# Work of the first graph block moved into the QKV stage, and a bias add moved into the main loop

**Trace summary.** The page is one execution under the profiler, slowest core; times in us unless marked ns, Lnnn a source line. Parts: engine busy times, 40 slices in busy tenths (PEclk is TensorE's granted clock), DMA queues, the critical chain, the costliest instruction groups (busy, mean ns, idle before and its releaser), DMA issues.

```text
span 593.9 us, 13385 instructions
## 1 busy us (share of the span) xinstructions
PE 535.5 (90%) x4332; PEld 424.0 (71%) x4332; DVE 457.9 (77%) x1207; ACT 214.6 (36%) x630; POOL 210.6 (35%) x286
## 2 busy tenths in 40 slices
PE   1799995379999999999999999999999977799995
PEld 0466764257788777787777877778887765688884
DVE  4686575978799999899998999989989987365302
ACT  0457764223344333443323433234332321321230
POOL 1887883921232222322323223232232213401502
PEclk9999998579999999999999999999999999799999
DMA  8732244002311101111010110101101001400300
GB/s 252 237 97 73 78 135 127 23 29 76 104 45 55 54 29 44 36 53 53 26 47 32 53 53 26 53 27 53 53 26 42 28 26 34 124 0 19 98 8 35
DMA packets 29561, 36.58 MB, mean 62 GB/s; under 512 B 3480, under 2 KB 24805, under 8 KB 29402
## 3 DMA queue, kind: packets, MB, share of 16 engines
q1 hardware_dynamic: 26298, 29.90, 15.4%
q0 software_dynamic: 2128, 5.22, 2.9%
q10 hardware_dynamic: 1104, 1.06, 0.6%
HBM read 21.83 MB, written 14.32 MB: 61 GB/s over the span
## 4 chain that ended last, share of the span: by engine, by line
issue 41%; PE 19%; DVE 17%; POOL 15%; ACT 4%; DMA 3%; POOLq 1%; DVEq 1%; SPq 0%; ACTq 0%
PE bank L1441 6%; PE bank L1452 5%; DVE oh L863 4%; POOL rs L539 3%; POOL xb L541 3%; POOL x1b L562 2%; POOL gxb L548 2%; POOL rs L558 2%; DVE hid L789 2%; PE bank L1406 2%; DMA xn<-in_x 2%; POOL e L448 1%; POOL rs L545 1%; DVE xb L952 1%; ACT oh L607 1%
## 5 line engine op out<-in xcount | busy, mean ns | idle before, releaser
L863 DVE TENSOR_TENSOR oh<-iota_n,blk 128x1024 f16<-128x1024 f16 x320 | 177.6, 611 | 2.3 <-ACT blk L634 1.3
L1406 PE MATMUL bank<-xn,adj 128*128 128x512 f16 x400 | 90.8, 382 | 0.0
L644 ACT ACTIVATE adj<-bank 128x320 f16<-128x320 f32 x160 | 62.2, 443 | 75.0 <-PE bank L1282 74.9
L1317 PE MATMUL bank<-x1t,w 128*128 128x128 f32 x640 | 77.0, 278 | 0.6 <-ACT x1t L658 0.5
L1327 PE MATMUL bank<-w,hid 128*128 128x256 f32 x320 | 77.1, 384 | 0.0
L1282 PE MATMUL bank<-oh 128*128 128x80 f16 x1280 | 62.3, 206 | 14.0 <-DVE oh L863 13.7
L1317 PEld LDWEIGHTS bank<-x1t,w 128*128 128x128 f32 x640 | 73.0, 192 | 2.0 <-ACT x1t L658 0.7
L1282 PEld LDWEIGHTS bank<-oh 128*128 128x128 f16 x1280 | 57.2, 102 | 22.8 <-DVE oh L863 10.7
L1406 PEld LDWEIGHTS bank<-xn,adj 128*128 128x128 f16 x400 | 39.4, 99 | 45.9 <-issue 1.3
L1327 PEld LDWEIGHTS bank<-w,hid 128*128 128x128 f32 x320 | 57.8, 190 | 6.2
L539 POOL TENSOR_TENSOR rs<-ves,minus_half 128x1 f32<-128x1 f32 x20 | 17.9, 895 | 115.5 <-DVE ves L894 115.5
(11 more groups left out here) (200 smaller groups left out, 910.9 us busy)
## 6 DMA issues: line engine op xcount, KB each, us to landing
xq_d<-hid SPq DMA_DIRECT2D x40, 128.0 KB, 1.7
io<-xq_d SPq DMA_DIRECT2D x40, 128.0 KB, 2.2
xb_d<-xb SPq DMA_DIRECT2D x20, 256.0 KB, 2.1
io<-in_x SPq DMA_DIRECT2D x19, 128.0 KB, 2.1
out<-xb SPq DMA_DIRECT2D x19, 128.0 KB, 1.9
w<-in_w SPq DMA_DIRECT2D x2, 1024.0 KB, 5.5
f<-in_f SPq DMA_DIRECT2D x2, 1024.0 KB, 7.3
xn<-in_x SPq DMA_DIRECT2D x3, 640.0 KB, 11.8
```

Source lines behind the costliest of these rows:

```text
L644: A.activation(adj[:, a.par, :, w * WPU * W:(w + 1) * WPU * W], pW[w % 2][:, 0:WPU * KEYS].rearrange("p (d c) -> p c d", c=NT), ACT.Copy). ...
L863: i = V.tensor_tensor(oh[:, w % OH, :, :].rearrange("p e (m r) -> p e m r", r=DUP), iota_n[:, 0:n].rearrange("p (m r) -> p m r", r=DUP).un ...
L1317: i = T.matmul(pH[m // 4][:, (m % 4) * P:(m % 4 + 1) * P], w_sb[:, k, m * P:(m + 1) * P], xt[:, k, :], start=(k == 0), stop=(k == DK - 1))
L1406: i = T.matmul(pG[:, :], adj[:, a.par, c, :], xn16[:, c, :], start=(c == 0), stop=(c == NT - 1))
```

**Old kernel.**

- median of 3 runs: 594.92 us (593.76 to 595.58)
- profiled execution: 595.68 us, span 593.9 us
- PE busy: 535.5 us (90%)
- DVE busy: 457.9 us (77%)
- ACT busy: 214.6 us (36%)
- POOL busy: 210.6 us (35%)
- mean granted clock of PE: 0.966 of full

**Task.**

```python
xn = layernorm(x)
# graph: mean over incoming edges, two linear maps
aggr = segment_sum(xn[src], dst) / maximum(count(dst), 1)
gnn = aggr @ W_l.T + xn @ W_r.T + b_r
# linear attention, 8 heads, phi(t) = t + 1 if t > 0 else exp(t)
q, k, v = phi(xn @ Wq + bq), phi(xn @ Wk + bk), xn @ Wv + bv
out = (q . (k^T v)) / (q . sum(k) + 1e-6) @ Wo + bo
h = layernorm(xn + out); mix = layernorm(h + relu(h @ W1 + b1) @ W2 + b2)
x = x + gnn + mix
# routed part: the 1249 rows with the highest weight
y = layernorm(x); w = y @ wr + br
x = x + y + scatter(w * (gelu(y @ f1 + b1) @ f2 + b2))
```

**Patch.** The edge keys are made in smaller pieces, one per QKV step; the flag, the transposes of the keys, the copies into columns, the one-hots of block 0, its windows and its adjacency follow in later QKV steps, through one PSUM bank (pE). To free it, the two accumulators of k^T v share one bank, which a matmul of zeros opens. In the loop, block 0 skips the one-hots and windows, and its head products come after its aggregation. POOL adds the attention bias for one block per step in the loop, where one loop over all blocks stood before it. The QKV loops of SP, ACT and DVE are unrolled. Two weight loads are issued in earlier steps, and the one-hot buffers lie over the edge buffers.

```diff
+FIND = 12
+UNIT0 = 17
...
+def after_first(t):
+
+    return t.j is not None or t.n > 0
...
-            weights = {2: (wo, w_o), 3: (wl, w_l), 4: (wrr, w_r), NT - 1: (w1, w_1), NT: (w2, w_2)}
+            weights = {4: (wo, w_o), 6: (wl, w_l), 8: (wrr, w_r), 10: (w1, w_1), 13: (w2, w_2)}
...
+            link(G.memset(acc[:, :, :], 0.0))
+            link(G.memset(dacc[:, :], 0.0))
             pool.wait_ge(s["var"], 1)
...
             def norm_tail(st):
                 t1, t2, t3 = st.back(1), st.back(2), st.back(3)
+                if st.real():
+                    xt = xn[:, bass.ds(st.i, 1), :].rearrange("p a f -> p (a f)")
+                    G.tensor_tensor(xt, xt, row["bo"], ALU.add).then_inc(s["xnb"], 1)
...
-            with pool.Fori(0, NT) as t:
-                xt = xn[:, bass.ds(t, 1), :].rearrange("p a f -> p (a f)")
-                G.tensor_tensor(xt, xt, row["bo"], ALU.add).then_inc(s["xnb"], 1)
...
+            def source_columns(g):
+
+                act.wait_ge(s["kcop"], g + 1)
+                out_, in_ = edge_columns(scol, pS, g)
+                A.activation(out_, in_, ACT.Copy).then_inc(s["scop"], 1)
+
+            def first_adj(w):
+
+                act.wait_ge(s["win"], w + 1)
+                A.activation(adj[:, 0, :, w * WPU * W:(w + 1) * WPU * W],
+                             pE[:, 0:WPU * KEYS].rearrange("p (d c) -> p c d", c=NT), ACT.Copy).then_inc(s["Aev"], 1)
+
+            for n in range(NT + 3):
+                if n in (UNIT0 + 2, UNIT0 + 3, UNIT0 + 4):
+                    first_adj(2 * (n - UNIT0) - 2)
+                if n < NT + 2:
+                    qkv(Tile(n))
+                if FIND <= n < FIND + WG:
+                    source_columns(n - FIND)
+                if n == FIND + 1:
+                    act.wait_ge(s["scop"], 1)
+                    act.wait_ge(s["kcop"], 1)
+                    block_keys(Tile(0))
+                if UNIT0 <= n < UNIT0 + 2:
+                    first_adj(n - UNIT0)
+                if n in (UNIT0 + 2, UNIT0 + 3, UNIT0 + 4):
+                    first_adj(2 * (n - UNIT0) - 1)
...
-            between = {1: lambda: statistics_of(1), 2: rest_of_statistics, 3: sources, 4: edge_keys,
-                       NT - 1: count_found}
+            between = {1: lambda: statistics_of(1), 2: rest_of_statistics, 3: chunk_of_source, 4: row_of_source,
+                       5: edge_keys, 6: keys_with_chunk, 7: keys_from_zero, 8: count_found, FIND - 1: all_found}
...
+            first_block = Tile(0)
+            for n in range(NT + 3):
+                qkv(Tile(n))
+                if n == UNIT0 - 2:
+                    dve.wait_ge(s["flag"], 1)
+                    fast = dve.value_load(flag[0:1, 0:1], min_val=0, max_val=1)
+                if UNIT0 - 2 <= n < UNIT0 + 4:
+                    one_hots(first_block, n - UNIT0 + 2)
+                if n == UNIT0 + 3:
+                    one_hots(first_block, 6)
+                    one_hots(first_block, 7)
...
+            def transpose_edges(g):
+
+                pe.wait_ge(s["flag"], 1)
+                wait(pe, s["scop"], g)
+                wait(pe, s["kcop"], g)
+                for part, e in ((pS, e_a), (pK, e_d)):
                     for j in range(TPW):
...
+                        i = T.transpose(part[:, j * GW:(j + 1) * GW], e[:, g, j * P:(j + 1) * P].bitcast(f32),
+                                        ident[0:GW, 0:GW])
                 i.then_inc(s["etr"], 1)
...
+            def first_window(w):
+
+                pe.wait_ge(s["oh"], w + 1)
+                if w == 0:
+                    pe.wait_ge(s["scop"], WG)
+                    pe.wait_ge(s["kcop"], WG)
+                else:
+                    pe.wait_ge(s["Aev"], w)
+                for v in range(WPU):
+                    for j in range(TPW):
+                        e = v * TPW + j
+                        i = T.matmul(pE[:, v * KEYS:(v + 1) * KEYS], oh_s[:, w % OH, e, :], oh_k[:, w % OH, e, :],
+                                     start=(j == 0), stop=(j == TPW - 1))
+                i.then_inc(s["win"], 1)
...
             def qkv(st):
-                if st.j is None and st.n == NT + 2:
+                if st.n == FIND - 2:
                     edges_found()
+                if FIND <= st.n < FIND + WG:
+                    transpose_edges(st.n - FIND)
+                if st.n in (UNIT0 + 2, UNIT0 + 3, UNIT0 + 4):
+                    first_window(2 * (st.n - UNIT0) - 2)
...
+                    if UNIT0 <= st.n < UNIT0 + 2:
+                        first_window(st.n - UNIT0)
+                    if st.n in (UNIT0 + 2, UNIT0 + 3, UNIT0 + 4):
+                        first_window(2 * (st.n - UNIT0) - 1)
...
+            T.matmul(bank[6][:, 0:DK * (P + 1)], acc[:, 0, 0:P], acc_m[:, 0:DK * (P + 1)], start=True, stop=False)
...
-                if a.real():
+                if a.real() and after_first(a):
                     window(a, 0)
                     window(a, 1)
...
+                    if not after_first(a):
+                        pe.wait_ge(s["kvm"], 1)
+                        heads(a)
```

More of the change, by code:

```diff
@@ L191, in gps_layer @@
         blk = sb("blk", [P, 2, 2, WPB * TPW * DUP], f16)
-        oh_m = sb("oh", [P, OH * (P + KEYS) * TPU // 2])
-        oh_s, at = over(oh_m, 0, [P, OH, TPU, P], f16)
-        oh_k, at = over(oh_m, at, [P, OH, TPU, KEYS], f16)
+        oh_s, at = over(e_m, WG * RUN, [P, OH, TPU, P], f16)
+        oh_k, at = over(e_m, at, [P, OH, TPU, KEYS], f16)
+        oh_m = sb("oh", [P, 8 * D + 4 * (P + 1) + 6 * NT])
         oh_e, at = over(oh_m, 0, [P, P], f16)
@@ L300, in gps_layer @@
         bank = [ctx.enter_context(nc.psum_tensor(f"bank{i}", [P, 512], f32)) for i in range(8)]
-        pT, pKV, pQ, pAcc = bank[0:2], bank[2:4], bank[4:6], bank[6:8]
+        pT, pKV, pQ, pE = bank[0:2], bank[2:4], bank[4:6], bank[7]
+        pAcc = [bank[6][:, k * (P + 1):(k + 1) * (P + 1)] for k in range(DK)]
         pW, pG, pX, pN, pH, pY = bank[0:2], bank[2], bank[3], bank[4], bank[5:7], bank[7]
-        pS, pK = (bank[0], bank[1], bank[4]), (bank[2], bank[3], bank[5])
+        pS, pK = pE[:, 0:TPW * GW], pE[:, TPW * GW:2 * TPW * GW]
         pF, pR, pC, pM = (bank[0], bank[2]), (bank[7], bank[4]), bank[1], (bank[0], bank[6])
@@ L311, in gps_layer @@
             xn2 wsum w base keys over cmp cnt_t digit mask tots totc pre slots ohb picked sids sidc wsc ybj T3 T3c F1 gel F2 yoc yo
-            f_in scop rows2_in xnb x1b atm
+            f_in scop kcop rows2_in xnb x1b atm
             sx ssrc sdst sg soh smm sc sacc""".split()
@@ L332, in gps_layer, with edge_columns @@
         NCONST = 39
[L333 to L340, removed]
+        VSET = 15
+        def edge_columns(cols_, part, g):
+            return (cols_[:, g * GW * TPW:(g + 1) * GW * TPW].rearrange("p (w j) -> p j w", j=TPW),
+                    part.rearrange("p (j w) -> p j w", j=TPW))
         block = ctx.enter_context(nc.Block())
@@ L365, in store @@
                     sp.dma_start(xq_d[t.i, :, D:2 * D], qp_s[:, t.par, :]).then_inc(s_sq[t.par], 16)
-                if st.j is None and st.n == 1:
+                if st.n == 1:
                     sp.dma_start(rowt[:, 2 * D:], rows[2 * D:NR * D + 1].partition_broadcast(P)).then_inc(s["rows2_in"], 16)
-                if st.j is None and st.n in weights:
+                if st.n in weights:
                     w_sb, w_in = weights[st.n]
                     sp.dma_start(w_sb[:, :, :], w_in.rearrange("(k p) n -> p k n", p=P)).then_inc(s["w_in"], 16)
-            steps(sp, NT + 3, store)
+            for n in range(NT + 3):
+                store(Tile(n))
             for u in range(2):
@@ L489, in _ @@
                 link(G.memset(head_of[r, h:h + 1], 1.0))
-            link(G.memset(acc[:, :, :], 0.0))
-            link(G.memset(dacc[:, :], 0.0))
             pool.wait_ge(s["rows2_in"], 16)
@@ L621, in qkv @@
                     A.activation(qexp[:, :], qneg[:, :], ACT.Exp, scale=-1.0).then_inc(s["qexp"], 1)
[L622 to L628, removed]
             def block_keys(b):
@@ L645, in adj_out @@
                              pW[w % 2][:, 0:WPU * KEYS].rearrange("p (d c) -> p c d", c=NT), ACT.Copy).then_inc(s["Aev"], 1)
-            act.wait_ge(s["vset"], VSET)
-            act.wait_ge(s["scop"], 3)
-            block_keys(Tile(0))
+            def source_columns(g):
[21 more added lines that the diff above has]
+                    first_adj(2 * (n - UNIT0) - 1)
+            act.wait_ge(s["scop"], WG)
+            act.wait_ge(s["kcop"], WG)
             def mix(st):
@@ L658, in mix @@
                     A.activation(x1t[:, :, :].rearrange("p k q -> p (k q)"), pX[:, 0:D], ACT.Copy).then_inc(s["T2c"], 1)
-                if a.real():
+                if a.real() and after_first(st):
                     adj_out(a, 0)
@@ L681, in mix @@
                     relu(1)
[L682 to L685, removed]
+                if a.real() and after_first(st):
```

(92 more changed lines are left out.)

**Estimate beforehand.** It took a nearly full PE in the QKV stage and the serial stretch behind it as what matters. Terms: -23 serial stretch, -2 clock, +6 QKV stage, +1 bias adds = -18 us, giving 577 us, range 571 to 585.

**Outcome.** The edit cost 1.1% of the run time.

The changed kernel takes 602.29 us (median of 13 executions, 596.02 to 604.2) where the kernel before takes 594.22 us (13 executions): ratio 1.0113, 95% interval 1.0092 to 1.0133. It is slower by about 1.1%. The forecast was 577 us.

A forecast was written before the change was run, and what follows sets the result against it.

The forecast's parts named there:

- 7 us of matmuls on PE: QKV stage: eight window groups and five transpose groups, about 0.57 and 0.45 us a group, added where PE has no slack.
- 4 us of one-hots on DVE: QKV stage: one-hots at the slow 2 us a pair exceed DVE's slack of about 1.2 us per tile, some 4 us.
- 5 us back: QKV stage: a 2.5 us lump stopping PE is split over three steps, and 2 us of transposes move earlier.
- the +6 us for the QKV stage: QKV stage: ends some 6 us later, from the added matmuls and one-hots less the time returned.
- 2 us a pair: QKV stage: one-hots charged at the slow figure measured beside POOL's work, 0.98 us each against 0.52 without it.
- The clock gain: Around the first aggregation: with the gap gone, aggregation takes 4.49 us instead of 5.28, other matmuls gain too; 2 us in all.
- 1 us in all: Loop: bias adds cost about 1 us each on POOL, in its idle time, so 1 us is charged in all.
- The serial stretch: Between QKV's end and block 0's aggregation: the wait falls from 23.3 to about 0.3 us, removing 23 us.
- The sentence on how it could end slower: Waits stretch twelve late QKV steps by 2 us, 20 bias adds cost 0.4 us each: about 602 us; chance slower 0.03.

**Why the prediction was wrong.**

The forecast was 577 us, 18 us faster; the kernel became 8.1 us slower (602.29 against 594.22).

**Main cause: PE waits at the head of the QKV steps.** The prediction reckoned the moved work in the QKV stage as throughput: 7 us of matmuls on PE, 4 us of one-hots on DVE, 5 us back, so a stage that ends 6 us later. It ended 17 us later (115.84 against 98.9, in one of the quickest executions), with PE busy less than before (38.20 of 47 us against 46.35). All moved work goes through one PSUM bank. The key transposes, and later one window of each pair, stood first in PE's step and had to wait until ACT had copied the group before out of that bank; ACT does so at the end of its step, which itself needs PE's Q product. PE stood still about 2.15 us in each of four steps and 2.18 us in each of three, together 15 us. With the same instructions put behind other matmuls of the same step, which run while ACT copies, the kernel took 581.14 us, 21.2 us less than the changed one. The step of the prediction that failed is the +6 us for the QKV stage, with its "7 us where PE has no slack": the matmuls were sized about right (five groups of transposes at 0.63 us and eight of windows at 0.45 us), but the waits between the engines stood in the sum at nothing. The question was not how much PE has to do but what its next instruction waits for. With the waits and the bias add's collision removed QKV ended at 99.1, practically where it ended before, so in that order even the charge of 6 us for the work was too high. One part that was too high is the one-hots: charged at 2 us a pair, they took 1.0 to 1.7 us in the QKV steps.

**The clock gain came only in the quick executions.** The prediction took 2 us of gain from matmuls at full clock, since the gap behind QKV goes. In an execution of 596.59 us the first aggregation did take 4.48 us instead of 5.28, and the granted clock between 99 and 128 us was 0.94 where it had been 0.65. But ten of 13 executions were slower, at 600.7 to 604.2 us. In one of 600.88 us the granted clock was 0.91, 0.86 and 0.74 in three stretches where the quick one had 1.00, 0.89 and 0.87; three K and V products took 3.0 to 3.2 us instead of 1.72 (one in the quick execution, 2.98 us), the first aggregation 7.22, and the loop began 4.4 us later. With transposes and windows put behind other matmuls, all K and V products of the steps in question took their normal time (1.7 to 1.8 us), and four executions lay between 579.09 and 582.11 us; with only the bias add moved, and the waits left in, nine of ten spread from 589.33 to 596.77. So the slow products go with the waits, though that waits of this length bring the clock down is read from this and was not tested by itself. The order on PE cost 14.8 us by the quick execution (block 1's aggregation starts at 132.37 with the waits, at 117.61 without), and the slower executions stand about 6 us further off (the median of 602.29 against 596.59).

Two things stay open: which execution falls into which group, and what slows the first aggregation. It took 6.05 to 6.16 us in the three kernels with the transposes moved, more than the 5.28 of before, although the gap behind QKV and most or all of the waits at the head of the steps are gone there; so this part of the forecast gain failed in those kernels too, and not by these waits. The Trainium skill ("TensorE: Matmul & The Clock Gate", section "A second HAM failure mode: psum-queue depth-cycling") tells of a kernel in which short idle times of PE between groups of matmuls that cycle through PSUM made the clock go back and forth. The trace agrees as far as it goes: the products of about 3 us lie among normal ones, in the steps with the waits of 2.15 to 2.18 us.

**The bias add in the loop was priced by the wrong engine.** It was put at 1 us in all, because POOL had idle time for it. It had; but for 0.91 us it runs beside four one-hots of DVE, which take 2.62 us instead of 2.08, and most of these 0.54 us lie on the loop's path: each block takes 18.86 us instead of 18.44, 7 us over 17 blocks. With the add moved some 4 us earlier in POOL's step, where DVE has no one-hots, the period was 18.42 us and the kernel 7.4 us faster (594.93 us). The loss belongs to the add alone: put into the kernel before by itself it gave 18.86 us a block too, and 595.17 us in all, because the one-hots of block 0 ran 8 us faster without POOL beside them. The prediction had read this very effect (0.98 against 0.52 us a one-hot) for block 0 and did not apply it to the place where the add went.

**What was right.** The serial stretch was there and is worth what was said. The gap between the end of QKV and the first aggregation fell from 23.3 us to 0.78 in the changed kernel. With transposes, windows and bias add at harmless places the aggregation of block 0 starts at 99.86 instead of 122.17, 22.3 us earlier (the forecast said 23), and the kernel takes 573.48 us against 593.97 of before in the same comparison, 20.5 us less. The sentence on how it could end slower also named both causes, waits of 2 us in the QKV steps and 0.4 us per block for the bias add, and came to 602 us. That it met the number is partly luck: it counted twelve steps, seven stood still, and the lower clock of most executions made up much of the difference. The mistake was to give this outcome a chance of 3%. Both causes could be read before the run: the first from the diff (a wait on a copy out of the only bank, put at the head of an in-order step whose period already was a ring of PE, ACT and DVE), the second from the one-hots, which took longer beside the same bias adds in the trace of before.

**What to carry to other kernels.**

When work is moved into a tight pipelined stage, write down for each moved instruction what it waits for and where in the other engine's step that is produced. An instruction that waits for the end of the other's step belongs behind work of its own engine that is ready, so that this work fills the time, and not first in the step, above all when a single PSUM bank passes between them (21.2 us here). Idle time of GpSimd is free only if VectorE, beside it, runs nothing that it slows; look at what lies under the slot before filling it. A stage with more waits may lose clock too, so count on more than the sum of the waits.

**What the runs showed of the hardware.**

An f32 add of two SBUF operands of 128x256 on GpSimd (0.91 us) lengthened four f16 one-hot comparisons of VectorE running beside it from 2.08 to 2.62 us; run beside f32 operations on PSUM and statistics, it left the one-hots at 2.08 us. In the QKV steps of the changed kernel TensorE stood idle for no longer than 2.2 us at a time, and the granted clock still fell in some stretches, and not alike in two executions of the same kernel (0.86 against 0.89, 0.91 against 1.00 in the same stretches); its 13 executions fall into two groups some 6 us apart.
